# Padded copies laid out by halves of rows, and a second normalisation in a new order

### What is the reference?

```python
q, k, v = (einsum('oc,ncij->noij', M, y) for M in (Wq, Wk, Wv))        # y = layer norm of x
weight = softmax((einsum('ncij,nchj->nihj', q, k)
                  + Gq * einsum('ncij,chi->nihj', q, rq)
                  + Gk * einsum('ncij,chi->nihj', k, rk)) / sqrt(C), axis=3)
x = x + einsum('nihj,nchj->ncij', weight, Gv1 * v) + einsum('nihj,chi->ncij', weight, Gv2 * rv)
t = x.reshape(B, H * W, C)
t = t + ffn(layer_norm(t))     # ffn: t @ W.T, batch norm over all tokens, then a sigmoid recurrence over the tokens
```

### Which lines change?

The padded layout has a new order: within each image, the half of the rows comes first (`b`), so a step of `jp` is 32 elements (128 bytes) and no longer 64. The weights use it too: the slot of `spread4` is now g, no longer the chunk, and half A's weights lie over half A of y. The turned copies of y and the weighing are cut into two instructions each. Half A's weights are spread after half A's scores and the first four relative pieces; before, all scores of both halves were awaited. Chunk 1 is weighed on VectorE and no longer on GpSimd. In the second normalisation, centring and scaling of unit 7 move from VectorE to GpSimd; units 6 and 7 have their statistics read from PSUM; the order of work changes on all engines, and there are fewer filling matmuls.

```diff
-        y_bd = spread4[:, :, :, :].rearrange("p q g (jp i t) -> p q g jp i t", i=C, t=RUN)
-        att_bd = spread4[:, :, :, :].rearrange("p x q (jp g i t) -> p x q jp g i t", g=2, i=HALF, t=RUN)
+        y_bd = spread4[:, :, :, :].rearrange("p q g (b jp i t) -> p q g b jp i t", b=2, i=HALF, t=RUN)
+        att_bd = spread4[:, :, :, :].rearrange("p g q (b jp i t) -> p g q b jp i t", b=2, i=HALF, t=RUN)
...
             def spread_att(n):
                 wait_weights(sp, n)
-                sp.wait_ge(S["score_b_high"], 1)
+                half, gs = n // 2, slice(2 * (n % 2), 2 * (n % 2) + 2)
+                sp.wait_ge(S["score_b_high" if half else "score_a"], 1)
+                sp.wait_ge(S["rel_product"], PIECES4 // 2 * (half + 1))
                 for q in range(Q):
-                    sp.dma_start(spread4[group(q), n, q, :], rel_tile[group(q), IMG * n:IMG * (n + 1)]
-                                 ).then_inc(S[f"att_in{n // 2}"], 16)
+                    sp.dma_start(spread4[group(q), gs, q, BANK * half:BANK * (half + 1)],
+                                 rel_tile[group(q), IMG * n:IMG * (n + 1)].rearrange("p (g k) -> p g k", g=2)
+                                 ).then_inc(S[f"att_in{half}"], 16)
...
             def weigh(n):
                 pool.wait_ge(S["weight_recip"], n + 1)
-                nc.gpsimd.tensor_tensor(turned_att[:, n, :, :, :], by_pairs(att_m[:, n, :, :]), recip_of(n), ALU.mult
-                                        ).then_inc(S["weights"], 1)
+                for g in range(2):
+                    nc.gpsimd.tensor_tensor(turned_att[:, n, g, :, :, :], by_pairs(att[:, n, g, :, :]), recip_of(2 * n + g), ALU.mult
+                                            ).then_inc(S["weights"], 1)
...
-                nc.scalar.copy(in_pairs(turned_y[q]), by_pairs(y[:, q, :, :])).then_inc(S["y_turned_act"], 1)
+                for b in range(2):
+                    nc.scalar.copy(in_pairs(turned_y[q])[:, b], by_pairs(y[:, q, HALF * b:HALF * (b + 1), :])).then_inc(S["y_turned_act"], 1)
...
             def bn_part(k):
-                dve.wait_ge(S["wx_ready"], k + 1)
-                nc.vector.bn_stats(bn[:, k, :], by_row(wx_q, k)).then_inc(S["bn_part"], 1)
+                if k < UNITS - 2:
+                    dve.wait_ge(S["wx_ready"], k + 1)
+                    nc.vector.bn_stats(bn[:, k, :], by_row(wx_q, k)).then_inc(S["bn_part"], 1)
                 else:
+                    dve.wait_ge(S["wx_product"], k + 1)
+                    nc.vector.bn_stats(bn[:, k, :], bank(WX_BANK[k % 2])).then_inc(S["bn_part"], 1)
...
-                                        u[:, q, :, j], y_bd[:, q, :, j // RUN, HALF * half:HALF * (half + 1), j % RUN],
+                                        u[:, q, :, j], y_bd[:, q, :, half, j // RUN, :, j % RUN],
...
-                                               r_fac[:, ROWS * n + k, :], y_bd[:, q, :, :, ROWS * n + k, :],
+                                               r_fac[:, ROWS * n + k, :], y_bd[:, q, :, n // 4, :, ROWS * (n % 4) + k, :],
...
-                                               rv_t[:, ROWS * n + k, :], att_bd[:, 2 * half + g // 2, :, :, g % 2, row + k, :],
+                                               rv_t[:, ROWS * n + k, :], att_bd[:, g, :, half, :, row + k, :],
...
-                                               v_t[:, j, g, :], att_bd[:, 2 * half + g // 2, :, j // RUN, g % 2, :, j % RUN],
+                                               v_t[:, j, g, :], att_bd[:, g, :, half, j // RUN, :, j % RUN],
...
-            blank_banks([0, 1] + [WARM_BANK] * 16)
-            for n in range(4):
-                project_wx(n)
-                blank_banks([WARM_BANK] * 4)
+            blank_banks([0, 1] + [WARM_BANK] * 8)
+            project_wx(0)
+            blank_banks([WARM_BANK] * 4)
+            project_wx(1)
             pe.wait_ge(S["x2_ready"], UNITS)
-            blank_banks([4, 5, 6, 7] + [WARM_BANK] * 10)
+            blank_banks([4, 5, 6, 7] + [WARM_BANK] * 6)
+            project_wx(2)
+            blank_banks([WARM_BANK] * 2)
+            project_wx(3)
             project_wx(4)
```

More of the change, by code:

```diff
@@ L80, in metaformer_kernel @@
         att = att_tile[:, :].rearrange("p (x g i j) -> p x g i j", x=CHUNKS, g=2, i=HALF)
-        turned_att = rel_tile[:, :].rearrange("p (x jp m t) -> p x m jp t", x=CHUNKS, m=C, t=RUN)
+        turned_att = rel_tile[:, :].rearrange("p (x g jp i t) -> p x g i jp t", x=CHUNKS, g=2, i=HALF, t=RUN)
         att_m = att_tile[:, :].rearrange("p (x m j) -> p x m j", x=CHUNKS, j=C)
@@ L131, in metaformer_kernel @@
         score_exp weight_sum weight_recip weights weights_dve wsum_product early_product early_ready value_product value_ready
-        relv_product relv_ready t_centred_dve x2_ready t_sum t_mean t_centred t_squared t_sum2 t_std t_rstd t_norm t_norm_dve
+        relv_product relv_ready x2_ready t_sum t_mean t_centred t_squared t_sum2 t_std t_rstd t_norm
         t_turned wx_product wx_ready bn_part bn_group  bn_mean bn_mean_s bn_off bn_spread
@@ L161, in in_pairs @@
         def in_pairs(t):
-            return t.rearrange("p (jp i t) -> p i jp t", i=C, t=RUN)
+            return t.rearrange("p (b jp i t) -> p b i jp t", b=2, i=HALF, t=RUN)
         def by_pairs(t):
@@ L167, in recip_of @@
         def recip_of(n):
-            return soft[:, 1, n, :].unsqueeze(2).unsqueeze(3).broadcast_to([P, C, C // RUN, RUN])
+            return soft[:, 1, n // 2, HALF * (n % 2):HALF * (n % 2 + 1)].unsqueeze(2).unsqueeze(3).broadcast_to([P, HALF, C // RUN, RUN])
         def wait_weights(eng, n):
[L171 to L174, removed]
+            eng.wait_ge(S["weights_dve" if n % 2 else "weights"], 2 * (n // 2 + 1))
         def unit(t, k):
@@ L286, in spread_y @@
             def spread_y(q):
-                sp.wait_ge(S["y_turned_act"], q + 1)
+                sp.wait_ge(S["y_turned_act"], 2 * (q + 1))
                 sp.wait_ge(S[f"spread_zero{q}"], 2 if q in (0, 3) else 1)
@@ L412, in _ @@
             weigh(0)
-            weigh(1)
             shift_scores(2)
@@ L432, in _ @@
             centre(1)
+            scale(0)
             centre(2)
             centre(3)
-            scale(0)
             scale(1)
+            centre(4)
             scale(2)
+            centre(5)
             scale(3)
-            centre(4)
-            centre(5)
             centre(6)
             scale(4)
+            centre(7)
             scale(5)
             scale(6)
+            scale(7)
             for n, r in ADDS:
@@ L564, in t_square @@
             def t_square(k):
[L565 to L568, removed]
+                act.wait_ge(S["t_centred"], k + 1)
                 if k >= 2:
@@ L581, in wx_out @@
                 act.wait_ge(S["wx_product"], k + 1)
+                if k >= UNITS - 2:
+                    act.wait_ge(S["bn_part"], k + 1)
                 nc.scalar.copy(by_row(wx_q, k), bank(WX_BANK[k % 2]).rearrange("p (i c) -> p i c", c=C)).then_inc(S["wx_ready"], 1)
@@ L586, in _ @@
             t_std(0)
+            t_std(1)
             t_square(2)
-            t_std(1)
             t_square(3)
             t_std(2)
+            wx_out(0)
+            t_square(4)
+            wx_out(1)
             t_std(3)
-            t_square(4)
-            wx_out(0)
+            t_std(4)
             t_square(5)
-            wx_out(1)
+            t_std(5)
             t_square(6)
+            t_square(7)
+            t_std(6)
             wx_out(2)
-            t_square(7)
-            t_std(4)
-            t_std(5)
             wx_out(3)
-            t_std(6)
+            wx_out(4)
             t_std(7)
-            wx_out(4)
             wx_out(5)
@@ L747, in weigh @@
                 dve.wait_ge(S["weight_recip"], n + 1)
-                nc.vector.tensor_tensor(turned_att[:, n, :, :, :], by_pairs(att_m[:, n, :, :]), recip_of(n), ALU.mult
-                                        ).then_inc(S["weights_dve"], 1)
+                for g in range(2):
+                    nc.vector.tensor_tensor(turned_att[:, n, g, :, :, :], by_pairs(att[:, n, g, :, :]), recip_of(2 * n + g), ALU.mult
+                                            ).then_inc(S["weights_dve"], 1)
             score_add(0)
@@ L756, in _ @@
             weight_sum(1)
+            weigh(1)
             score_add(2)
@@ L774, in residual, with t_sum @@
                                         unit(x2, k), ALU.add).then_inc(S["x2_ready"], 1)
+            def t_sum(k):
                 dve.wait_ge(S["x2_ready"], k + 1)
                 nc.vector.tensor_reduce(stat2[:, 0, k, :], unit(x2, k), AX_X, ALU.add).then_inc(S["t_sum"], 1)
[L777 to L781, removed]
             def t_sum2(k):
@@ L790, in t_rstd @@
                 nc.vector.reciprocal(stat2[:, 3, k, :], stat2[:, 3, k, :]).then_inc(S["t_rstd"], 1)
[L791 to L796, removed]
@@ L798, in t_turn @@
             def t_turn(k):
[L799 to L802, removed]
+                dve.wait_ge(S["t_norm"], k + 1)
```

(52 more changed lines are left out.)

### What does the profiler show before the change?

How to read it: one execution, slowest core, us unless ns; L and a number is a source line. 1 busy time by engine, 2 the same in 40 slices (tenths; PEclk the granted TensorE clock), 3 DMA queues, 4 the chain that set the end, 5 groups by cost and what they waited for, 6 DMA issues and landing times.

```text
span 147.7 us, 4779 instructions
## 1 busy us (share of the span) xinstructions
PE 113.8 (77%) x2102; PEld 80.9 (55%) x2102; DVE 100.7 (68%) x148; ACT 79.0 (53%) x146; POOL 61.0 (41%) x69
## 2 busy tenths in 40 slices
PE   0697995967899999991498598599994987999300
PEld 0322231667887668991498597544331336999300
DVE  5898646060300199789593079999879969788992
ACT  8958767704449997363620003506252459999400
POOL 8995919820000001978820033998052000004940
PEclk9999999999999999999559999999999999999985
DMA  4882640762000000009345200000000000000567
GB/s 142 288 230 37 142 107 0 177 178 83 4 4 4 0 0 4 4 4 208 81 101 129 63 4 7 7 0 0 4 0 0 0 0 0 4 0 0 168 191 209
DMA packets 8287, 9.55 MB, mean 65 GB/s; under 512 B 2316, under 2 KB 6412, under 8 KB 8268
## 3 DMA queue, kind: packets, MB, share of 16 engines
q1 hardware_dynamic: 8268, 9.26, 24.5%
HBM read 2.97 MB, written 2.10 MB: 34 GB/s over the span
## 4 chain that ended last, share of the span: by engine, by line
DVE 28%; PE 28%; ACT 19%; issue 10%; SPq 5%; DMA 4%; POOL 3%; ACTq 0%
PE ps L983 8%; ACT rel_tile L492 6%; PE ps L1019 6%; PE ps L998 5%; ACT warm L634 4%; DVE xin L345 3%; SPq L290 3%; DVE stat L671 3%; DVE u_tile L772 3%; PE ps L1031 3%; DVE y_tile L351 3%; DVE stat L785 3%; DMA xin<-in_x_dram 2%; PE ps L1007 2%; DVE rel_tile L803 2%
## 5 line engine op out<-in xcount | busy, mean ns | idle before, releaser
L401 POOL TENSOR_TENSOR att_tile<-att_tile,soft 128x1024 f32<-128x1024 f32 x4 | 7.8, 1955 | 28.8 <-DVE soft L732 28.8
L492 ACT COPY rel_tile<-ps 128x512 f32<-128x512 f32 x8 | 15.4, 1977 | 4.4 <-PE ps L998 4.3
L571 ACT ACTIVATE square<-y_tile 128x512 f32<-128x512 f32 x8 | 5.1, 640 | 22.6 <-POOL y_tile L422 19.9
L998 PE MATMUL ps<-spread,r_fac 128*32 128x128 f32 x256 | 16.3, 406 | 0.9 <-ACT rel_tile L492 0.7
L351 POOL TENSOR_TENSOR y_tile<-xin,u_tile 128x256 f32<-128x256 f32 (+1 forms) x7 | 7.1, 1048 | 23.5 <-DVE xin L345 23.5
L726 DVE TENSOR_TENSOR att_tile<-ps,rel_tile 128x1024 f32<-128x1024 f32 x4 | 8.3, 2063 | 12.5 <-ACT rel_tile L492 12.5
L1019 PE MATMUL ps<-spread,rv_t 128*32 128x128 f32 x256 | 11.4, 353 | 5.1 <-issue 5.1
L1091 PE MATMUL ps<-blank 128*128 128x512 bf16 x64 | 15.1, 379 | 0.0
L998 PEld LDWEIGHTS ps<-spread,r_fac 128*32 128x32 f32 x256 | 12.3, 126 | 4.5 <-ACT rel_tile L492 3.6
L983 PE MATMUL ps<-spread,u_tile 128*32 128x64 f32 x512 | 12.6, 253 | 2.6 <-issue 1.3
L983 PEld LDWEIGHTS ps<-spread,u_tile 128*32 128x32 f32 x512 | 12.2, 192 | 3.2 <-issue 3.0
(11 more groups left out here) (108 smaller groups left out, 227.2 us busy)
## 6 DMA issues: line engine op xcount, KB each, us to landing
spread<-rel_tile SPq DMA_DIRECT2D x16, 128.0 KB, 2.4
out_dram<-y_tile SPq DMA_DIRECT2D x8, 256.0 KB, 2.3
xin<-in_x_dram SPq DMA_DIRECT2D x3, 512.0 KB, 4.9
spread<-att_tile SPq DMA_DIRECT2D x12, 128.0 KB, 2.4
xin<-in_x_dram SPq DMA_DIRECT2D x2, 256.0 KB, 2.8
spread<-u_tile SPq DMA_DIRECT2D x4, 128.0 KB, 2.3
att_tile<-in_L_conv_rv_dram SPq DMA_DIRECT2D x4, 128.0 KB, 2.5
att_tile<-in_L_conv_rq_dram SPq DMA_DIRECT2D x1, 128.0 KB, 6.1
```

The lines of the kernel that those rows point to most:

```text
L492: nc.scalar.copy(rel[:, n // 4, :, rows, :], side_bank(n).rearrange("p (i g j) -> p g i j", i=ROWS, g=G)).then_inc(S["rel_ready"], 1)
L998: ins = nc.tensor.matmul(side_bank(n)[group(q), P * k:P * (k + 1)].rearrange("p (g jp t) -> p g jp t", g=G, t=RUN), r_fac[:, ROWS * n + k, ...
```

### How fast was the old version?

| what | value |
|---|---|
| time, median of 3 runs | 149.83 us (149.29 to 151.29) |
| time of the profiled execution | 149.44 us |
| its span | 147.7 us |
| TensorE busy | 113.8 us (77%) |
| VectorE busy | 100.7 us (68%) |
| ScalarE busy | 79.0 us (53%) |
| GpSimd busy | 61.0 us (41%) |
| granted TensorE clock, mean | 0.959 |
| chain that ended last, largest shares | VectorE 28%, TensorE 28%, ScalarE 19% |

### What was predicted before the run?

The prediction took a chain through the relative scores, slowed by colliding reads, to bound the kernel. 149.8 - 9.0 - 1.2 + 0.3 = 139.9 us, plus 1.1 us for partly colliding reads, gave 141.0 us, range 138.5 to 149.3 us.

### Faster or slower?

The edit saved 5.0% of the run time.

The changed kernel takes 142.47 us (141.12 to 143.29) where the kernel before takes 149.83 us: ratio 0.950, 95% interval 0.942 to 0.959, 7.4 us less. Medians are over all runs of a kernel, ratios and their intervals over its fast runs alone, so the two can differ a little. The profiled execution took 142.43 us, its span is 140.6 us.

What follows compares the result with a forecast made beforehand.

Steps and rivals of the forecast that it cites:

- The main cause of the gain: Relative scores: four column groups' reads at the same offset of four planes collide in SBUF; a piece takes 2.1 us, not 1.2.
- steps of 128 bytes spread the reads: Relative scores and relative values: the new layout, with runs 128 bytes apart, spreads the colliding reads in both stages.
- 1.1 us in general: Whole kernel: 1.1 us added to the sum of 139.9 us for reads that still collide in part.
- A relative piece falls from 2.1 to 1.2 us: Relative scores: four pieces at 1.2 us let half A's addition start 4.6 us earlier.
- The addition is 3.4 us shorter, the maximum 1.3 us: Half A's scores on VectorE: both shorten by these amounts, less 0.3 us for exponentials queued behind the last copies.
- Of these 9.3 us, 9.0 us reach the start of half A's relative values: Chain before half A's relative values: TensorE waits for half A's copies at its end, so 9.0 us reach the end.
- limited by their issue as before: Spreads of the weights: their copies stay limited by their issue; no gain or cost was given.
- The reads of the weights are spread by the new layout just as well: Relative values: the new layout spreads these reads as in the relative scores; no cost was given.
- The removed wait on half B's scores: Before half A's spreads: cost nothing before because the weights were later, but would hold in the faster stage.
- The second normalisation gives 1.2 us: VectorE loses a 0.94 us scaling and a centring, last statistics skip a ScalarE copy, GpSimd's queue grows: 1.2 us gained.
- Turning y in two pieces costs 0.3 us: Turned copies of y: cutting them into two pieces adds 0.3 us.
- The strongest way to a slower kernel: Relative values: collision whatever the step makes eight pieces 0.9 us longer, 156 us; slower at all had chance 0.08.

### Why was the prediction right, and where it was off?

The forecast was 141.0 us, with 138.5 to 149.3 us as its range; 142.47 us was measured. The stage meant is that of the relative scores: TensorE makes them in eight pieces from the padded copy of y, ScalarE copies each piece out of PSUM, and VectorE adds them to the scores and takes the maximum, for half A (16 of the 32 rows) and then half B. The main cause of the gain is the one the forecast named, and it is shown: in the kernel before, TensorE's four column groups read four planes of the padded copy, 16 KB apart, in steps of 256 bytes and so always at the same offset within 256 bytes, and this slowed TensorE, ScalarE and VectorE together. With the new layout of y alone the kernel took 141.84 us where the kernel before took 150.53 us; with the old layout and only 128 unused bytes behind each plane it took 140.60 us; with 256 unused bytes, which bring the offsets together again, 150.96 us where the kernel before took 150.75 us. In the profiles the stretch from the first relative piece to half A's relative values fell from 31.5 to 24.1 us, as much as the whole time; the other stretches cancel to within 0.3 us.

Two steps of this account are argued and not shown. That the reads meet in SBUF is inferred from VectorE's maximum, which touches no PSUM and still took 2.52 us instead of 1.22 us. And the forecast took it that steps of 128 bytes spread the reads. By the code the four streams still start at the same offset of their planes; but each now alternates between two offsets within 256 bytes, so streams that are out of step can miss each other, which with steps of 256 bytes they never can. The time of the eight pieces with the new layout, 9.4 to 11.2 us where the moved planes gave 8.8 us, fits this, but no run tests it.

That the total came within 1.5 us of the forecast is in part luck: the gain in front of half A's relative values was put 1.6 us too high and half B's relative values got slower unforeseen, while the forecast had added 1.1 us in general and put the second normalisation too low. Point by point:

- **A relative piece falls from 2.1 to 1.2 us, so half A's first addition starts 4.6 us earlier.** Right: counted from the first piece, it starts 6.0 us behind it and not 10.4 us, 4.5 us earlier.
- **The addition is 3.4 us shorter, the maximum 1.3 us, less 0.3 us because the exponentials queue behind the last copies.** Right: 4.67 to 1.22 us and 2.52 to 1.22 us; from the end of the maximum to the weights of half A's first chunk it took 7.4 us where it took 7.0 us before.
- **Of these 9.3 us, 9.0 us reach the start of half A's relative values.** Off in size: 7.4 us did (31.5 to 24.1 us). The profiles show where most of the missing 1.6 us went. From the first issue of a spread (the DMAs that write the weights into the padded tile) to the relative values (TensorE's first work on them) it took 6.83 us before (65.35 to 72.18 us) and 8.26 us after (57.59 to 65.85 us). The forecast left the eight spreads of half A limited by their issue as before, but one of those issues took three times as long. The issues of the first ones, in the kernel before (duration in ns, lowest, median and highest):

```profile
L296 SPq DMA_DIRECT2D spread<-rel_tile x4: 518/592/593, 65.4 to 67.2; - x4
```

  and in the kernel after:

```profile
L296 SPq DMA_DIRECT2D spread<-rel_tile x3: 610/678/1771, 57.6 to 59.0; - x3
```

  One issue of 1.77 us against 0.59 us is 1.2 us. It comes with the faster stage: in all five profiles with fast relative pieces one of half A's eight issues took 1.40 to 1.77 us, and in the three with slow pieces none took more than 0.60 us. So it isn't the new form of the spreads: with the planes moved by 128 bytes the longest took 1.40 us, by 256 bytes 0.60 us, both with the old form. The kernel before has one of 2.04 us too, but among half B's spreads, where it did no visible harm. Why an issue is long was not tried.
- **The reads of the weights are spread by the new layout just as well.** Wrong. Half B's relative values took 4.86 us before and 6.36 us after. Part of this is the clock: the stretch from 78.5 to 84.9 us had a mean granted clock of 0.73, partly at the lower of TensorE's two levels (1.2 and 2.4 GHz), where before it was 1.00; TensorE had just been idle for 2.15 us, before for 1.38 us. But at a granted clock of 1.00 they took 5.64 us in the changed kernel with the wait put back and 5.73 us in a second profile of the changed kernel. With the weights still in the old layout they took 4.85 us with the layout of y alone, and 4.84 us with the new second normalisation alone, so the new order on VectorE and GpSimd beside them isn't the reason. The new layout costs the weights' reads 0.8 to 0.9 us, where the forecast had nothing; the 1.1 us that it added in general, for reads that still collide in part, covered it.
- **The removed wait on half B's scores cost nothing before, but would hold in the faster stage.** Right, and small. With this wait put back the first spread was issued 0.5 us after its weights were ready (56.51 and 57.03 us); without it, 0.02 us after (57.57 and 57.59 us). In the whole time it can't be seen: 140.22 us with the wait, ratio 0.938 (0.925 to 0.952), and for the changed kernel itself 0.950 (0.942 to 0.959) and again 0.926 (0.909 to 0.942).
- **The second normalisation gives 1.2 us.** Too small: alone it took the kernel to 147.59 us, ratio 0.980 (0.973 to 0.987), some 3 us. The profiles show 1.6 us of it, 0.9 us inside the stage (21.1 to 20.2 us) and 0.7 us because half B's residuals no longer wait behind older work on VectorE; the rest isn't accounted for.
- **Turning y in two pieces costs 0.3 us.** Not shown. The turned copy of an image took 1.17 us in two pieces and 1.09 us in one. The first relative piece came 1.0 us later in the changed kernel. But with y turned in one piece it came 0.3 us later with the planes moved by 128 bytes, 0.5 us with the new second normalisation alone and 1.1 us with the planes moved by 256 bytes, and in the second profile of the changed kernel only 0.05 us later. So the 1.0 us can't be told from the spread between executions.

The strongest way to a slower kernel was that four planes read at once collide whatever the step, and would then slow the relative values too, for 156 us in all. It is ruled out: with the planes moved by 128 bytes the same four planes were read at once with the same step, and a piece took 1.1 us. The relative values did get slower, by the 0.8 to 0.9 us above and not by the 7 us that this way would have cost.

### What carries over to other kernels?

When an instruction takes twice as long as its twin of the same shape at the same granted clock, and other engines slow down beside it, compare the addresses of the streams that run at the same time before changing any order or wait. Here the tile positions of TensorE read four planes at once; 128 bytes of padding behind each plane brought as much as a rewrite with new layouts, waits and orders. And a wait costs at most the time by which its releaser comes later than everything else that the waiting instruction needs: here 0.5 us, and nothing in the kernel before.

### What did the runs show of the hardware?

Reads by TensorE can slow ScalarE and VectorE. While the relative pieces ran in the kernel before, ScalarE's PSUM copies took 2.1 us and not 0.60 us, and a VectorE maximum over an SBUF tile 2.52 us and not 1.22 us, at a full granted TensorE clock and with GpSimd idle. Moving the planes by 128 bytes ended both, moving them by 256 bytes did not (1.98 us and 1.96 us). The Trainium skill, page "SBUF — State Buffer", section "SBUF: two separate sides", says that on the engines' side only the port pair of VectorE and GpSimd contends, and that "PE, ACT, and DVE's dedicated pair never wait on anyone". These runs differ from that sentence, and the measurement decides: what the engines wait for here depends on the offsets that TensorE reads.

The time of the eight pieces has more than two values: at a full granted clock they took 8.8 us with the moved planes, 9.4 us and 9.7 us in two kernels with the new layout of y, and 10.2 us and 11.2 us in two executions of the changed kernel. So the new layout doesn't end the collision fully, or not always; what makes one kernel differ between executions, and which offsets are best, was not tried.
